# Cross attention: the splitting of the row maxima moved from VectorE to GpSimd, with a new order of TensorE's side jobs and of GpSimd's work

**Trace summary.** The page is one execution under the profiler, slowest core; times in us unless marked ns, Lnnn a source line. Parts: engine busy times, 40 slices in busy tenths (PEclk is TensorE's granted clock), DMA queues, the critical chain, the costliest instruction groups (busy, mean ns, idle before and its releaser), DMA issues.

```text
span 1915.6 us, 23857 instructions
## 1 busy us (share of the span) xinstructions
PE 1633.7 (85%) x6816; PEld 692.8 (36%) x6816; DVE 1085.8 (57%) x2115; ACT 936.0 (49%) x1213; POOL 403.4 (21%) x643
## 2 busy tenths in 40 slices
PE   3288999999999999954888888888889878899999
PEld 1022232323232322322233343333333345557666
DVE  3166776667676767734777777777777410021220
ACT  1176777777777776711354545545555600032221
POOL 2203131212222221017323424244241000000000
PEclk9599999999999999967798889999999999999999
DMA  3303030303030303003332233332322236500000
GB/s 137 71 1 72 1 72 1 73 0 71 0 72 0 72 0 72 1 33 115 98 109 84 73 90 97 102 90 76 100 65 72 57 83 153 149 11 21 12 22 23
DMA packets 92505, 117.40 MB, mean 61 GB/s; under 512 B 8546, under 2 KB 82851, under 8 KB 91139
## 3 DMA queue, kind: packets, MB, share of 16 engines
q1 hardware_dynamic: 87938, 107.23, 20.8%
q10 hardware_dynamic: 4480, 9.18, 1.9%
HBM read 82.43 MB, written 33.95 MB: 61 GB/s over the span
## 4 chain that ended last, share of the span: by engine, by line
PE 67%; DVE 9%; issue 6%; DMA 6%; POOL 5%; ACT 4%; SPq 3%; ACTq 0%; DVEq 0%; POOLq 0%
PE psum L541 10%; PE psum L641 6%; PE psum L808 6%; PE psum L799 6%; PE psum L667 6%; PE psum L653 5%; PE psum L507 3%; PE psum L531 3%; PE psum L631 3%; PE psum L554 3%; PE psum L522 3%; PE psum L618 3%; DMA heads<-scr_k 2%; PE psum L749 2%; DVE mx L1376 2%
## 5 line engine op out<-in xcount | busy, mean ns | idle before, releaser
L1277 DVE SCALAR_TENSOR_TENSOR SS<-psum,cs,G 128x512 f32<-128x512 f32 x512 | 358.6, 746 | 250.7 <-PE psum L554 173.8
L1376 DVE TENSOR_REDUCE mx<-psum 128x1 f32<-128x512 f32 x512 | 334.8, 687 | 117.6 <-PE psum L641 113.7
L933 ACT ACTIVATE PP<-psum 128x1024 f32<-128x1024 f32 x256 | 259.8, 1021 | 219.9 <-PE psum L653 203.3
L855 ACT ACTIVATE PP<-SS 128x1024 f32<-128x1024 f32 x256 | 270.3, 1056 | 80.4 <-DVE SS L1277 78.3
L541 PE MATMUL psum<-PP,v 128*64 128x512 f32 x1024 | 289.1, 644 | 2.6 <-ACT PP L855 0.8
L641 PE MATMUL psum<-heads 96*128 96x512 bf16 x512 | 196.0, 416 | 57.1 <-DVE mx L1376 53.7
L849 ACT ACTIVATE G<-psum,cs 128x512 f32<-128x512 f32 x256 | 175.1, 684 | 125.0 <-PE psum L531 116.2
L531 PE MATMUL psum<-heads 128*128 128x512 f16 x256 | 104.0, 406 | 84.3 <-DMA heads<-scr_k 42.4
L653 PE MATMUL psum<-heads 99*128 99x512 bf16 x508 | 162.7, 405 | 13.1 <-issue 11.4
L667 PE MATMUL psum<-PP,vx 128*32 128x512 f32 x1024 | 143.0, 632 | 5.2 <-ACT PP L933 5.2
L641 PEld LDWEIGHTS psum<-heads 96*128 96x128 bf16 x512 | 51.4, 101 | 243.6 <-DVE mx L1376 194.9
(11 more groups left out here) (190 smaller groups left out, 2011.4 us busy)
## 6 DMA issues: line engine op xcount, KB each, us to landing
scr_xk<-part SPq DMA_DIRECT2D x96, 128.0 KB
heads<-scr_xk SPq DMA_DIRECT2D x32, 384.0 KB, 4.1
heads<-scr_q SPq DMA_DIRECT2D x32, 256.0 KB, 5.8
heads<-scr_k SPq DMA_DIRECT2D x32, 256.0 KB, 6.6
v<-in_mask SPq DMA_DIRECT2D x8, 1024.0 KB, 4.9
scr_k<-part SPq DMA_DIRECT2D x48, 128.0 KB
scr_xq<-part SPq DMA_DIRECT2D x48, 128.0 KB
heads<-scr_xq SPq DMA_DIRECT2D x32, 192.0 KB, 3.0
```

The lines of the kernel that those rows point to most:

```text
L855: nc.scalar.activation(PP[:, kb // 2, 2 * (kb % 2):2 * (kb % 2) + 2], SS[:, kb % 2], ACT.Exp).then_inc(exp_done, 1)
L933: nc.scalar.activation(PP[:, kb % 2, 2 * p:2 * p + 2], psum[:, 2 * p:2 * p + 2], ACT.Exp, scale=float(XD) ** -0.5).then_inc(xexp_done, 1)
L1277: vec.scalar_tensor_tensor(SS[:, kb % 2, half], PAIR[kb % 2][half][:], cs[:, half, h:h + 1], G[:, kb % 2], ALU.mult, (ALU.add, ALU.subtrac ...
L1376: vec.tensor_reduce(mx[:, i % NB, 4 * g + i // NB:4 * g + i // NB + 1], MAXB[i % 2], AX.X, ALU.max, negate=True).then_inc(m_done, 1)
```

**Old kernel.**

- time, median of 3 (lowest to highest): 1914.03 us (1912.93 to 1916.97)
- the profiled execution's own time: 1917.42 us
- span of the profiled execution: 1915.6 us
- mean granted TensorE clock: 0.928
- busy: TensorE (PE): 1633.7 us (85%)
- busy: VectorE (DVE): 1085.8 us (57%)
- busy: ScalarE (ACT): 936.0 us (49%)
- busy: GpSimd (POOL): 403.4 us (21%)
- share of the chain that ended last, TensorE: 67%
- one sequence of the cross attention, 1170.6 to 1249.1 us: 78.5 us, PE busy 67.83, DVE 60.04, ACT 41.49, POOL 29.15

**Reference program.**

```python
def _L0_xattn_ref(q, k, v, w_q, w_k, w_v, w_o, mask):
    ...
    scores = jnp.einsum('bhqd,bhkd->bhqk', Q, K) / jnp.sqrt(jnp.float32(D_K))
    scores = jnp.where(mask == 0, jnp.float32(NEG_INF), scores)
    attn = jax.nn.softmax(scores, axis=-1)
    x = jnp.einsum('bhqk,bhkd->bhqd', attn, V)
    x = x.transpose(0, 2, 1, 3).reshape(B, S, D_MODEL)
    return x @ w_o.T
...
x = x + _L0_xattn_ref(_layernorm(x, axis=-1), ctx_1024, ctx_1024, ..., mask_Bx1xSxS2_if1)
```

**Patch.** split_maxima leaves VectorE's program and stands in GpSimd's, with its first cast written as an addition of zero; the same semaphores release it and are released by it. In the list of side jobs the four mxT jobs go from LATE in units 0, 4, 8, 12 to EARLY in units 1, 5, 9, 13; the output products "o" from units 5 and 7 (both EARLY) to 4 (EARLY) and 5 (LATE); the groups, count, q 0 and k 0 move too. GpSimd computes the reciprocal root of sequence b + 2 (cross_deviations) ahead of its wait for the v job instead of behind it, and the k parts ahead of the q parts.

```diff
 CROSS_JOBS = (
-    (0, LATE, "mxT", 0), (1, LATE, "group", 3), (2, EARLY, "yT", 0), (2, LATE, "k", 1), (3, EARLY, "yT", 1),
-    (3, LATE, "q", 1), (4, LATE, "mxT", 1), (5, EARLY, "o", 0), (5, LATE, "group", 0), (6, LATE, "v", 0),
-    (7, EARLY, "o", 1), (7, LATE, "v", 1), (8, LATE, "mxT", 2), (9, EARLY, "count", 0), (9, LATE, "group", 1),
-    (10, LATE, "xT", 0), (11, LATE, "xT", 1), (12, LATE, "mxT", 3), (13, LATE, "q", 0), (14, LATE, "k", 0),
-    (15, LATE, "group", 2))
+    (0, LATE, "group", 3), (1, EARLY, "mxT", 0), (2, EARLY, "yT", 0), (2, LATE, "k", 1), (3, EARLY, "yT", 1),
+    (3, LATE, "q", 1), (4, EARLY, "o", 0), (4, LATE, "group", 0), (5, EARLY, "mxT", 1), (5, LATE, "o", 1),
+    (6, LATE, "v", 0), (7, LATE, "v", 1), (8, LATE, "group", 1), (9, EARLY, "mxT", 2), (9, LATE, "count", 0),
+    (10, LATE, "xT", 0), (11, LATE, "xT", 1), (12, EARLY, "k", 0), (12, LATE, "group", 2), (13, EARLY, "mxT", 3),
+    (14, EARLY, "q", 0))
...
@@ GpSimd @@
+            def split_maxima(s, g):
+
+                pool.wait_ge(m_done, at(s, 16, FREE + 16))
+                m = mx[:, :, 4 * g:4 * g + 4]
+                p3 = mxp[:, :, 0:12].rearrange("p t (j h) -> p t j h", j=3)
+                free = zero[:].rearrange("p (a b) -> p a b", a=1).broadcast_to([P, NB, 4])
+                link(nc.gpsimd.tensor_tensor(p3[:, :, 0], m, free, ALU.add))
+                link(nc.gpsimd.tensor_tensor(mxr[:], m, p3[:, :, 0], ALU.subtract))
+                link(nc.gpsimd.tensor_copy(p3[:, :, 1], mxr[:]))
+                nc.gpsimd.tensor_tensor(p3[:, :, 2], mxr[:], p3[:, :, 1], ALU.subtract).then_inc(mx_ready, 1)
...
             def cross_sequence(b, jobs, one, two):
                 new_turn()
+                split_maxima(4 * b + 1, 1)
                 pool.wait_ge(xpv_done, at(b, 16, FREE))
                 place_values(3)
...
                     mask_bias(b + 1)
                     cross_parts(KC + 1, b + 1, jobs.of["k", 1])
                     cross_parts(1, b + 1, jobs.of["q", 1])
+                split_maxima(4 * b + 2, 2)
+                if two:
+                    cross_deviations(b + 2)
+                if one:
                     pool.wait_ge(xjob_read, jobs.of["v", 1] + 2)
                     pool.wait_ge(xpv_done, at(b, 16, FREE + 4))
                     place_values(0)
-                if two:
-                    cross_deviations(b + 2)
+                split_maxima(4 * b + 3, 3)
                 if one:
                     pool.wait_ge(xpv_done, at(b, 16, FREE + 8))
                     place_values(1)
+                    split_maxima(4 * b + 4, 0)
+                if two:
+                    cross_parts(KC, b + 2, jobs.of["k", 0])
+                if one:
                     pool.wait_ge(xpv_done, at(b, 16, FREE + 12))
                     place_values(2)
                 if two:
                     cross_parts(0, b + 2, jobs.of["q", 0])
-                    cross_parts(KC, b + 2, jobs.of["k", 0])
...
@@ VectorE @@
-            def split_maxima(s, g):
-
-                dve.wait_ge(m_done, at(s, 16, FREE + 16))
-                m = mx[:, :, 4 * g:4 * g + 4]
-                p3 = mxp[:, :, 0:12].rearrange("p t (j h) -> p t j h", j=3)
-                link(vec.tensor_copy(p3[:, :, 0], m))
-                link(vec.tensor_tensor(mxr[:], m, p3[:, :, 0], ALU.subtract))
-                link(vec.tensor_copy(p3[:, :, 1], mxr[:]))
-                vec.tensor_tensor(p3[:, :, 2], mxr[:], p3[:, :, 1], ALU.subtract).then_inc(mx_ready, 1)
...
                 for t in range(UNITS):
                     g, kb = t // NB, t % NB
                     s, maxima = 4 * b + g, one or g < 2
-                    if kb == 0 and (one or g < 3):
-                        split_maxima(s + 1, (g + 1) % 4)
                     if maxima:
```

More of the change, by code:

```diff
@@ L1170, in _ @@
             cross_parts(0, 1, CROSS_AHEAD.index(("q", 0, 1)))
+            split_maxima(0, 0)
             cross_sequence(0, cross_first(), True, True)
@@ L1498, in _ @@
                     max_tile(s, s, i)
-                if s == 0:
-                    split_maxima(0, 0)
             cross_sequence(0, cross_first(), True, True)
```

**Forecast.** TensorE was taken to set the cross attention's pace, stopping whenever VectorE is late with a max tile. Savings of 25 + 9 + 6 + 5 - 5 = 40 us gave 1874 us, range 1858 to 1895 us (8 in 10).

**After the run.** New time over old: 0.9888, so faster.

The kernel after takes 1895.61 us in the median of 4 runs (1889.70 to 1901.63), the kernel before on the same chip 1915.50 us (1912.93 to 1919.09). The ratio is 0.9888 with a 95% interval of 0.9850 to 0.9926: the change saves 19.9 us, half of the 40 us that were forecast. The time lies at the upper edge of the forecast range: 0.6 us above its 1895 us as it stands, and just inside (1892.6 us) when the ratio is applied to the 1914.03 us that the forecast started from.

The account below looks back on a forecast made before the run.

Parts of the forecast that it names:

- The collision: At each sequence's start in the cross attention, VectorE's small cast takes 3.52 us because it ends with GpSimd's 3.60 us copy.
- The excess of 25.4 us lies on the path and goes: VectorE's split operations in the cross attention take 38.2 us instead of 12.8 us undisturbed; counted as 25 us saved.
- The clock, 9 us: Each avoided TensorE stop saves 2.5 us of half-clock work; 15 us over 6 stops, of which 9 us counted.
- The earlier root, 6 us: Earlier reciprocal root removes most of VectorE's 22.2 us wait before the normalisation, except in the first two sequences; 6 us counted.
- The undisturbed part of the splits, 5 us: Time the splits take on VectorE even without disturbance, said to be partly hidden; 5 us counted as saved.
- The new order "costs nothing": Moved output products and groups fill the same bank in another order, at no cost.
- GpSimd reaching the second split late, 5 us: TensorE may wait in unit 5 for GpSimd, behind bias and k and q parts; under 1 us a sequence, 5 us lost.
- the way to the slow side: GpSimd delays splits by 7 us or more in 8 sequences, TensorE waits for transposes, the clock falls there; 1925 us.

**Why the prediction had the direction right and the sum wrong.**

**What brought the time.** The change is 19.9 us faster (1895.61 against 1915.50 us), and one part of it does that alone: with only the reciprocal root computed before GpSimd's wait for the v job, the kernel takes 1897.91 us against 1919.05 us, ratio 0.9894, where the whole change has 0.9888. In sequences 0 to 5 of the kernel before, VectorE waited 2.0 us for that root before the normalisation, and TensorE 2.5 us behind it for VectorE; the earlier root takes both waits away. The splits on GpSimd and the new order together add nothing that can be measured to this: in the profiles they make sequences 3 to 6 16 us shorter than the root alone does, and the rest of the stage 19 us longer. Whether they would bring something without the earlier root was not run.

**The collision, right.** The splits were VectorE's small operations, and the prediction said that VectorE's cast of 128x16 numbers takes 3.52 us because GpSimd's copy of 3.60 us holds it up. With that copy cut to 4 columns, the 25 casts take 0.175 us each on average instead of 0.844 us. The Trainium skill, "SBUF — State Buffer", section "Who interferes with whom", says that a VectorE operation in a 2-port mode, which a cast can enter, and a GpSimd operation exclude each other for the whole instruction. The trace agrees: the copy runs from 1006.47 to 1010.07 us, and the cast that starts at 1006.58 us ends at 1010.10 us.

**"The excess of 25.4 us lies on the path and goes": the step that failed.** This was the time by which the splits took longer than undisturbed. It went from VectorE, but it was on TensorE's path only at the starts of sequences 3 to 6, in four stops of 4.17 to 4.44 us, 17.0 us together. There the first group of four heads fell by 7 us each (in sequence 3 from 23.04 to 16.03 us, the granted clock from 0.85 to 1.00). At the starts of sequences 1, 2 and 7 TensorE stood still for another reason at the same time: 3.65, 3.87 and 3.72 us for "issue" before, and 5.05, 5.53 and 4.58 us after. The row that the prediction itself quoted named issue, and VectorE's cast beside it was taken for the cause. These stops come with TensorE's branch for masks, which the program jumps over: with that branch left out they are gone, the kernel after takes 1871.90 us and the kernel before 1910.53 us, and the same change is worth 38.6 us. That this is close to the 40 us that were forecast is partly luck, since the root, counted at 6 us, brings 21 us by itself in the kernel with both branches. The Trainium skill, "Runtime: NRT & Kernel Launch", section "Instruction fetch mechanics", says that a taken branch out of the prefetched pages makes the engine fetch code before it goes on. The trace agrees where it shows code being fetched: in the kernel before, two packets of an instruction queue move in the 6 us around each of the stops of sequences 1, 2 and 7, and none from 1091 to 1411 us, over the starts of sequences 3 to 6, which run the same jump and have no such stop.

**The clock, 9 us, not borne out as a gain of its own.** Each avoided stop was to save 2.5 us of half clock. Over the cross attention TensorE's busy time for the same 2848 operations fell by 1.6 us (584.05 to 582.49 us). In sequence 3 the half clock went from the first group, but the second group went from a clock of 1.00 to 0.93 and from 22.77 to 24.44 us. With GpSimd's copies cut short instead, the same happened: the first group 6.0 us shorter, the second and third 1.5 and 3.0 us longer, with clocks of 0.93 and 0.83. As long as a 3 us stop stays behind (in unit 5, where VectorE checks the mask), the low clock can show up there. Sequence 6 has no such stop and kept its whole gain, 6.7 us with the change (69.7 to 63.0 us).

**The earlier root, 6 us, too small.** The direction was right, the size was 21 us. VectorE's waiting for it fell by 11.8 us (22.2 to 10.4), of which about half was counted. But TensorE lost 2.4 us behind each 2.0 us, and in sequences 0 to 2 another 1.6 us to half clock.

**The undisturbed part of the splits, 5 us, not tested by itself.** The nearest measurement is the first group of sequence 3: 17.06 us with GpSimd's copies cut short and the splits on VectorE, 16.03 us with the splits on GpSimd and the new order, so 1.0 us a sequence, to which the new order may have added or from which it may have taken.

**The new order "costs nothing": wrong.** With the splits kept on VectorE the new order makes 1927.74 us, 29.8 us more than the root alone. GpSimd's long copies then hit both casts (a stop of 6.02 us instead of 4.17 us), the second group of sequence 3 runs at a clock of 0.87 instead of 1.00 (25.68 us instead of 22.77 us), and the issue stops grow by some 1.3 us. With the splits on GpSimd, the groups after the first still take 1.6, 0.5 and 1.6 us longer in sequence 3 than with the root alone, the first of these at a clock of 0.93 instead of 1.00.

**GpSimd reaching the second split late, 5 us: about the right size, in another place.** It was forecast as under 1 us in every sequence. TensorE waited for a split 1.94 us ahead of sequence 0 and 2.82 us in it, and nowhere later. Behind the second of these the clock fell, and that group of four heads took 24.15 us, against 19.67 us in the same order with the splits on VectorE. In the later sequences the new list, which has the transposes half a unit later, covers GpSimd's delay: with the old list in its place TensorE waits 45.9 us in 12 places from 850 to 1500 us and the kernel takes 1947.48 us. TensorE waiting for these transposes was the way to the slow side that the prediction feared, and the new list is what kept it off.

**What to carry to other kernels.**

When two engines stand still over the same stretch, removing one wait gains nothing until the other is gone: read the releaser in each sequence of a loop, not on one of them or in a sum over all. A short wait of an engine off the path, repeated every round, can be worth more than the most conspicuous stop, as the 2.0 us wait for the root was here: test the smallest part of a change alone. A stop also costs the clock behind it. Here that cost moved to the next stop where one was left, and went only where none was, so count it once, at the end.

**What was not expected of the hardware.**

- With an unused branch in its program TensorE stood for 3.65 to 5.53 us at three of seven starts of a sequence, and for nothing like it at the four others. In the kernel before two packets of the instruction queue q8 move at each of the three and none at the four. Why those four need no fetch is open.
- The length of that stop depends on TensorE's order before it: 3.81 and 4.09 us with the old list, 5.05 and 5.53 us with the new one (sequences 1 and 2). The reason was not tested.
- The half clock (0.50, 1.2 GHz) behind a stop is not a fixed price. Behind the same stop of 3.08 us in unit 5 it came in sequence 3 of the kernel with short copies and did not in sequence 3 of the kernel before, which had paid at its start.
